# Layer 0: column blocks fetched in pairs, and another closing phase

**Trace summary.** The page is one execution under the profiler, slowest core; times in us unless marked ns, Lnnn a source line. Parts: engine busy times, 40 slices in busy tenths (PEclk is TensorE's granted clock), DMA queues, the critical chain, the costliest instruction groups (busy, mean ns, idle before and its releaser), DMA issues.

```text
span 539.6 us, 9229 instructions
## 1 busy us (share of the span) xinstructions
PE 497.9 (92%) x3158; PEld 455.4 (84%) x3158; DVE 347.8 (64%) x678; ACT 224.7 (42%) x337; POOL 132.2 (25%) x282
## 2 busy tenths in 40 slices
PE   2889799967999999999978999999999999999983
PEld 1889799967988888888866999999999999999971
DVE  1777688667966888888834545566665555555543
ACT  3666677655563434424413333343323333333310
POOL 1112111388412443443430010111111111111112
PEclk9999999997899999999999999999999999999976
DMA  8999999990046234234310222222212122222000
GB/s 297 346 365 315 332 339 342 410 383 5 1 162 229 96 139 155 86 147 155 109 48 0 80 79 87 89 89 87 83 30 77 73 87 87 87 87 89 10 11 22
DMA packets 37900, 77.13 MB, mean 143 GB/s; under 512 B 2032, under 2 KB 28912, under 8 KB 30960
## 3 DMA queue, kind: packets, MB, share of 16 engines
q1 hardware_dynamic: 37024, 74.86, 39.9%
q10 hardware_dynamic: 848, 1.90, 1.1%
HBM read 74.66 MB, written 2.10 MB: 142 GB/s over the span
## 4 chain that ended last, share of the span: by engine, by line
PE 71%; DMA 13%; DVE 5%; ACT 3%; POOL 3%; issue 2%; SPq 1%; POOLq 0%; DVEq 0%; ACTq 0%
PE psum L1129 21%; DMA raw<-adjT_dram 11%; PE psum L1286 6%; PE psum L1284 6%; PE psum L1285 6%; PE psum L1191 5%; PE psum L1193 5%; PE psum L1192 5%; PE psum L1272 5%; PE psum L1304 3%; DMA incidences<-adjT_dram 2%; DVE keyT_lo L719 2%; ACT keyT_hi L521 2%; POOL veps L452 1%; DVE stage L712 1%
## 5 line engine op out<-in xcount | busy, mean ns | idle before, releaser
L1129 PE MATMUL psum<-X,incidences 128*128 128x256 f32 x512 | 117.8, 379 | 0.0
L1129 PEld LDWEIGHTS psum<-X,incidences 128*128 128x128 f32 x512 | 94.0, 190 | 11.0
L1284 PE MATMUL psum<-opA_hi,part_hi 128*128 128x256 f32 x256 | 76.1, 297 | 0.0
L655 ACT ACTIVATE part_hi<-psum 128x512 fp32r<-128x512 f32 x64 | 36.5, 597 | 89.3 <-PE psum L1272 88.8
L1286 PE MATMUL psum<-opA_hi,part_lo 128*128 128x256 f32 x256 | 73.1, 285 | 0.0
L1285 PE MATMUL psum<-opA_lo,part_hi 128*128 128x256 f32 x256 | 73.1, 285 | 0.0
L1084 PE MATMUL psum<-opA_hi,keyT_hi 128*128 128x256 f32 x192 | 58.1, 303 | 8.9 <-DVE opA_lo L725 8.8
L436 POOL TENSOR_TENSOR veps<-mv,ln_eps 128x1 f32<-128x1 f32 x32 | 6.4, 200 | 227.5 <-DVE mv L747 227.5
L1191 PE MATMUL psum<-keyT_hi,q_hi 128*128 128x512 f32 x128 | 54.9, 429 | 0.0
L1088 PE MATMUL psum<-opA_hi,keyT_lo 128*128 128x256 f32 x192 | 54.9, 286 | 0.0
L1086 PE MATMUL psum<-opA_lo,keyT_hi 128*128 128x256 f32 x192 | 54.8, 286 | 0.0
(11 more groups left out here) (171 smaller groups left out, 1079.1 us busy)
## 6 DMA issues: line engine op xcount, KB each, us to landing
raw<-adjT_dram SPq DMA_DIRECT2D x16, 1024.0 KB, 4.8
raw<-adj_dram SPq DMA_DIRECT2D x16, 1024.0 KB, 4.9
raw<-adjT_dram SPq DMA_DIRECT2D x16, 768.0 KB, 7.6
X<-adj_dram SPq DMA_DIRECT2D x8, 1024.0 KB, 9.7
incidences<-adj_dram SPq DMA_DIRECT2D x8, 1024.0 KB, 10.2
X<-adjT_dram SPq DMA_DIRECT2D x2, 1024.0 KB, 10.0
X<-x_dram SPq DMA_DIRECT2D x2, 1024.0 KB, 13.8
incidences<-adjT_dram SPq DMA_DIRECT2D x2, 1024.0 KB, 13.6
```

The source lines that it names most:

```text
L1129: last = nc.tensor.matmul(acc_weighted[s], inc[s][:, j * P:(j + 1) * P], X[:, j, :], start=j == 0, stop=j == TILES - 1)
L1284: nc.tensor.matmul(attended, hi, opA_hi[:, j, :], start=j == 0, stop=False)
```

**Timings so far.**

| what | value |
|---|---|
| time, median of 3 runs | 539.71 us (536.92 to 541.8) |
| profiled execution, its own time | 541.52 us |
| profiled execution, span | 539.6 us |
| mean granted TensorE clock | 0.972 of full |
| PE busy | 497.9 us (92%) |
| DVE busy | 347.8 us (64%) |
| ACT busy | 224.7 us (42%) |
| POOL busy | 132.2 us (25%) |
| moved by DMA | 77.13 MB, 37900 packets, 28912 of them under 2 KB |

**Task.**

```python
def _L0_gnn_ref(x, adj_matrix, weight):
    n = adj_matrix.shape[0]
    deg = jnp.sum(adj_matrix, axis=1)
    dinv = (deg + 1.0) ** (-0.5)
    aug = dinv[:, None] * (adj_matrix + jnp.eye(n, dtype=adj_matrix.dtype)) * dinv[None, :]
    return jax.nn.relu(aug @ x @ weight)
...
x = _layernorm(x + _L0_gnn_ref(x, adj, L0_gnn_weight), axis=-1)
x = _layernorm(x + _L1_gnn_ref(x, adj), axis=-1)
x = _layernorm(x + _L2_gnn_ref(x, adj, adj, L2_gnn_Wq, ...), axis=-1)
x = _layernorm(x + _L3_gnn_ref(x, adj, L3_gnn_Wks, ...), axis=-1)
```

**Patch.** The adjacency columns of layer 0 are fetched for two j at once, into a buffer of two pairs: the transfers then have runs of 1 KB where they had 512 B. Columns 0 and 1 are still fetched singly. The input xT comes in five parts instead of four, the first of 256 KB instead of 512 KB, and the second is issued behind row tile 1 and column 1 instead of ahead of them. The buffer `stage` moves, the count's unused output goes to `part_lo`, and a constant is made by ScalarE instead of GpSimd. In the closing phase the residual sum is written into X itself and normed in place, GpSimd makes scale and shift for groups of 4, 4, 4, 2 and 2 tiles, VectorE adds the identity of the rest tiles in place of GpSimd, rcount is computed after the first group, and TensorE, ScalarE and VectorE take their work in another order.

```diff
+XT_PARTS = ((0, 2), (2, 4), (4, 8), (8, 12), (12, 16))
+NORM_GROUPS = ((0, 4), (4, 8), (8, 12), (12, 14), (14, 16))
...
+        with nc.sbuf_tensor("column_pairs", [P, 2, HELD, 2, P], F32) as column_pairs:
+            pass
...
+        def column_block(j):
+
+            return column_pairs[:, (j // 2) % 2, :, j % 2, :]
+
+        def column_landed(eng, j):
+
+            if j < 2:
+                eng.wait_ge(first_col_in[j], 16)
+            else:
+                p = j // 2
+                eng.wait_ge(col_in[p % 2], (p + 1) // 2 * 16)
...
-            def columns(j):
-
-                wait(sp, col_lo, j - 1)
-                sp.dma_start(raw[:, j % 2, 0:HELD * P].rearrange("p (t i) -> p t i", i=P),
-                             col_blocks[:, 0:HELD, j, :]).then_inc(col_in[j % 2], 16)
+            def first_columns(j):
+
+                sp.dma_start(column_block(j), col_blocks[:, 0:HELD, j, :]).then_inc(first_col_in[j], 16)
+
+            def column_pair(p):
+
+                wait(sp, col_lo, 2 * (p - 1))
+                sp.dma_start(column_pairs[:, p % 2, :, :, :].rearrange("p t j i -> p t (j i)"),
+                             col_blocks[:, 0:HELD, 2 * p:2 * p + 2, :].rearrange("p t j i -> p t (j i)"))\
+                    .then_inc(col_in[p % 2], 16)
 
             def transposed_rows(k):
 
-                cols = slice(k * BLK, (k + 1) * BLK)
+                cols = slice(XT_PARTS[k][0] * P, XT_PARTS[k][1] * P)
...
-            for j in range(TILES):
+            for j in range(2):
                 rows(j)
-                columns(j)
-                if j in (0, 3, 7):
-                    transposed_rows((j + 1) // 4 + 1)
+                first_columns(j)
+            transposed_rows(1)
+            for p in range(1, TILES // 2):
+                rows(2 * p)
+                column_pair(p)
+                rows(2 * p + 1)
+                if p in (1, 2, 4):
+                    transposed_rows({1: 2, 2: 3, 4: 4}[p])
             rest(0)
             rest(1)
...
+            sp.wait_ge(col_lo, TILES)
...
             pool.wait_ge(ident_in_sem, 16)
             for j in range(TILES):
+                if j == 0:
+                    degree(j)
                 if j < HELD:
                     add_ident(j)
-                degree(j)
-            for r in range(REST):
-                pool.wait_ge(rest_in[r], 16)
-                block = row_slot[r][:, (HELD + r) * P:(HELD + r + 1) * P]
-                nc.gpsimd.tensor_tensor(block, block, ident[:, :], ALU.add).then_inc(rest_ident, 1)
-
-            pool.wait_ge(degree_step, 1)
-            nc.gpsimd.tensor_tensor(rcount[:, :], count_safe[:, :], minus_half[:, :], ALU.pow)\
-                .then_inc(rcount_done, 1)
...
-            for u in range(TILES):
-                b = u % 4
-                pool.wait_ge(L0["mv"], u + 1)
-                nc.gpsimd.tensor_tensor(veps0[:, b, :], mv0[:, b, 1:2], ln_eps[:, :], ALU.add).then_inc(L0["veps"], 1)
-                pool.wait_ge(L0["veps"], u + 1)
-                nc.gpsimd.tensor_tensor(rstd0[:, b, :], veps0[:, b, :], minus_half[:, 0:1], ALU.pow)\
-                    .then_inc(L0["rstd"], 1)
-                pool.wait_ge(L0["rstd"], u + 1)
-                wait(pool, L0["xn"], u - 3)
-                nc.gpsimd.tensor_scalar(shift0[:, b, :], mv0[:, b, 0:1], rstd0[:, b, :], -1.0, ALU.mult, ALU.mult)\
-                    .then_inc(L0["shift"], 1)
+            def group_scale(g):
+
+                lo, hi = NORM_GROUPS[g]
+                part = slice(lo, hi)
+                mean, var = (mv0[:, part, k:k + 1].rearrange("p t o -> p (t o)") for k in range(2))
+                pool.wait_ge(L0["mv"], hi)
+                nc.gpsimd.tensor_tensor(veps0[:, part], var, ln_eps_row[:, part], ALU.add).then_inc(L0["scale"], 1)
+                pool.wait_ge(L0["scale"], 4 * g + 1)
+                nc.gpsimd.tensor_tensor(rstd0[:, part], veps0[:, part], minus_half[:, part], ALU.pow)\
+                    .then_inc(L0["scale"], 1)
+                pool.wait_ge(L0["scale"], 4 * g + 2)
+                nc.gpsimd.tensor_tensor(mean_rstd0[:, part], mean, rstd0[:, part], ALU.mult)\
+                    .then_inc(L0["scale"], 1)
+                pool.wait_ge(L0["scale"], 4 * g + 3)
+                nc.gpsimd.tensor_tensor(shift0[:, part], mean_rstd0[:, part], minus_one[:, part], ALU.mult)\
+                    .then_inc(L0["scale"], 1)
+
+            for g in range(len(NORM_GROUPS)):
+                group_scale(g)
+                if g == 0:
+                    pool.wait_ge(degree_step, 1)
+                    nc.gpsimd.tensor_tensor(rcount[:, :], count_safe[:, :], minus_half[:, :], ALU.pow)\
+                        .then_inc(rcount_done, 1)
...
-                wait(act, L0["xn"], u - 3)
-                nc.scalar.activation(sum0[u % 4], acc0[u], ACT.Relu, scale=dinv[:, u:u + 1]).then_inc(L0["relu"], 1)
-
-            def norm0(u):
-
-                act.wait_ge(L0["shift"], u + 1)
-                nc.scalar.activation(X[:, u, :], sum0[u % 4], ACT.Identity, bias=shift0[:, u % 4, :],
-                                     scale=rstd0[:, u % 4, :]).then_inc(L0["xn"], 1)
+                wait(act, L0["y"], u - 3)
+                nc.scalar.activation(branch[u % 4], acc0[u], ACT.Relu, scale=dinv[:, u:u + 1]).then_inc(L0["relu"], 1)
+
+            def norm_group(g):
+
+                act.wait_ge(L0["scale"], 4 * g + 4)
+                for u in range(*NORM_GROUPS[g]):
+                    nc.scalar.activation(X[:, u, :], X[:, u, :], ACT.Identity, bias=shift0[:, u:u + 1],
+                                         scale=rstd0[:, u:u + 1]).then_inc(L0["xn"], 1)
 
             rest_split_hi(0)
             rest_split_hi(1)
-            for u in range(TILES):
+            for u in range(8):
                 relu(u)
-                if u == 4:
-                    rest_split_hi(2)
-                if u == 6:
-                    act.wait_ge(rcount_done, 1)
-                    for k in range(2):
-                        head_diagonal(k, k)
-                if u == 8:
-                    rest_split_hi(3)
-                if u == TILES - 2:
-                    act.wait_ge(F["rows_ps"], 1)
-                    nc.scalar.activation(wq_rows[:, :, :], wq_rows_out, ACT.Copy).then_inc(F["wq_rows"], 1)
-                if u >= 2:
-                    norm0(u - 2)
-            norm0(TILES - 2)
-            norm0(TILES - 1)
+            norm_group(0)
+            rest_split_hi(2)
+            for u in range(8, HELD):
+                relu(u)
+            norm_group(1)
+            rest_split_hi(3)
+            relu(HELD)
+            act.wait_ge(rcount_done, 1)
+            for k in range(2):
+                head_diagonal(k, k)
+            relu(HELD + 1)
+            norm_group(2)
+            relu(HELD + 2)
+            norm_group(3)
+            relu(HELD + 3)
+            act.wait_ge(F["rows_ps"], 1)
+            nc.scalar.activation(wq_rows[:, :, :], wq_rows_out, ACT.Copy).then_inc(F["wq_rows"], 1)
+            norm_group(4)
...
             def columns_lo(j):
 
                 dve.wait_ge(col_hi, j + 1)
-                cols = slice(0, HELD * P)
-                nc.vector.tensor_tensor(keyT_lo[:, j % 2, cols], raw[:, j % 2, cols], f32(keyT_hi[:, j % 2, cols]),
-                                        ALU.subtract).then_inc(col_lo, 1)
+                hi, lo = (key[:, j % 2, 0:HELD * P].rearrange("p (t i) -> p t i", i=P) for key in (keyT_hi, keyT_lo))
+                nc.vector.tensor_tensor(lo, column_block(j), f32(hi), ALU.subtract).then_inc(col_lo, 1)
...
+            def rest_add_ident(r):
+
+                dve.wait_ge(rest_in[r], 16)
+                block = row_slot[r][:, (HELD + r) * P:(HELD + r + 1) * P]
+                nc.vector.tensor_tensor(block, block, ident[:, :], ALU.add).then_inc(rest_ident, 1)
+
             def rest_split_lo(r):
 
                 dve.wait_ge(rest_hi, r + 1)
+                if r == 0:
+                    dve.wait_ge(row_counted, TILES)
                 nc.vector.tensor_tensor(whole_lo[r], row_slot[r], f32(whole_hi[r]), ALU.subtract).then_inc(rest_lo, 1)
 
             for j in range(TILES):
...
             def sum_and_statistics(u):
 
-                b = u % 4
                 if u % (TILES // 2) == 0:
                     dve.wait_ge(x_in[u // (TILES // 2)], 16)
                 dve.wait_ge(L0["relu"], u + 1)
-                nc.vector.tensor_tensor(sum0[b], sum0[b], X[:, u, :], ALU.add).then_inc(L0["y"], 1)
+                nc.vector.tensor_tensor(X[:, u, :], branch[u % 4], X[:, u, :], ALU.add).then_inc(L0["y"], 1)
                 dve.wait_ge(L0["y"], u + 1)
-                nc.vector.bn_stats(stats0[:, b, :], sum0[b]).then_inc(L0["stats"], 1)
+                nc.vector.bn_stats(stats0[:, u, :], X[:, u, :]).then_inc(L0["stats"], 1)
                 dve.wait_ge(L0["stats"], u + 1)
-                wait(dve, L0["shift"], u - 3)
-                own_instruction(dve, dve_held)
```

(114 more changed lines are left out.)

**Predicted.** It took the kernel as bound by transfers where the change acts, TensorE close behind. Layer 1 starting near 134 us instead of 145.89 gained 12 us, less 1 us for clock lost later: 529 us, 80% range 522 to 537.

**Outcome.** Faster: a run takes 0.61% less time than it did.

The change took 535.38 us (median of 20 runs, 533.65 to 539.72), the kernel before 539.21 us in the same session (20 runs, 536.23 to 541.8). The ratio is 0.9939, 95% interval 0.9924 to 0.9954. That is a gain of 0.6%; by the medians it is 3.8 us (the ratios here are as recorded with the runs and are not quotients of the medians), where 10.7 us were forecast and a chance of 0.15 was given to anything within 1%; the time itself lies inside the range. The profiled execution of the kernel before lay near the upper end of its runs as well (541.52 us).

What follows compares the result with a forecast made beforehand.

Steps and rivals of the forecast that it cites:

- The transfers: Layer 0 column fetching: 1 KB runs save 0.6 us on each of 14 columns, 8 us; last rest tile lands near 102.
- Column 1 two us sooner: Start of the column stage: column 1, landing at 18.1 us, comes 2 us sooner with less ahead of it.
- TensorE's share of a column: Column stage: 38 matmuls of 0.125 us, 4.75 us a column, 76 us for 16, ending near 97 us.
- The closing phase: Between held sums and layer 1: waits of 5.0 and 2.5 us, with the lowered clock behind them, mostly go.
- the 9 us: Closing phase: allowance for new waits on VectorE, which splits the third and fourth rest tile between the statistics.
- the forecast start of layer 1 at 134 us: End of the closing phase: layer 1 starts near 134 us instead of 145.89, 12 us gained.
- The way to the other side: Closing phase: VectorE's order delays late rest tiles, TensorE's clock falls, the earlier start is lost: 543 us; chance of slower 0.05.
- All behind layer 1's start keeps its length: From layer 1 on: lengths stay, so the gain is what layer 1's start moves, less 1 us for clock lost later.

**Why the prediction was right in its direction and wrong in its size.**

**What happened.** The change gains 0.6% because the transfers of 1 KB runs are quicker, and it would have gained 1.6% if the closing phase (all that follows the 12 sums held in PSUM, up to layer 1) had been left as it was: with the new fetching alone the kernel took 531.21 us (ratio 0.9841), with the new closing phase alone 540.35 us (1.0016, no difference), with both 535.38 us (0.9939). The main cause of the small gain is where the new order puts the preparation of the weight folding. VectorE copies the turned weight out of PSUM only after the statistics of all 16 tiles; TensorE, done with the last rest sum (the last of the four output tiles summed afterwards) and the turning, waits 3.27 us for that copy with nothing else to do, and its granted clock falls to 0.50 (1.2 of 2.4 GHz) from about 133 to 146.6 us, under the folding (7.81 us instead of 3.85) and the first 32 matmuls of layer 1 (9.42 instead of 7.01). With only the turning put before the last rest sum and the copies before the last statistics, the changed kernel took 528.19 us (0.9802, four runs).

**The transfers: right.** The prediction gave the longer runs 0.6 us per column, 8 us in all. The rate in the column stage rose from 328 to 386 GB/s, so a row tile and a column (1.835 MB) take 4.75 instead of 5.59 us, 0.84 less, and the queues fall quiet some 8 us sooner (their share drops to 0.17 at 112 to 114 us, before to 0.43 at 120 to 122). That it is the length of the runs is shown: with the new fetching alone, but each pair split into two transfers of 512 B runs, the rate was 334 GB/s and the time 538.49 us instead of 531.21. The Trainium skill, in "DMA: Bandwidth & Descriptors", Specifications, puts the least size for line rate at 512 B and more; here runs of 512 B were clearly slower than runs of 1 KB, and the measurement decides.

**Column 1 two us sooner: right, and worth little.** The prediction had column 1 land 2 us sooner. It landed at 16.23 us instead of 18.11, but all that went of TensorE's waits there was one of 0.37 us, and the second pair, fetched as one transfer of 1.5 MB, brought a wait of 1.77 us, as the kernel before had at the same place (1.79 us). In both profiles of the change the clock fell to 0.50 behind it, for 3.4 us, which costs 1.7 us by estimate; in the kernel before it stayed at 1.00.

**TensorE's share of a column: mis-sized.** The prediction took 38 matmuls of 0.125 us, 4.75 us a column, and had the held sums done near 97 us. It also read "busy all the time" off four microseconds, 92 to 96; from 40 to 80 us TensorE was idle for 3.25 in the kernel before. The trace of the change shows 5.18 us a column with TensorE never idle: 36 matmuls of 0.12 us, and 0.87 us for the two fp32 matmuls that make x times the weight and that were counted like the others. Over 16 columns that is 7 us. The transfers got quicker than TensorE, so 8 us of transfer time became only 2.7 us on the path: the held sums end at 102.72 us instead of 105.46. That is 4.2 us of waits that went (4.6 instead of 8.8), less the clock behind the second pair.

**The closing phase: the step that failed.** The prediction said that the old waits of 5.0 and 2.5 us, with the lowered clock behind them, mostly go, and left 9 us for new waits on VectorE. The new waits were smaller than that, 2.7, 0.4 and 3.3 us, 6.4 together; but the 9 us counted waits only, and behind the last of them the clock took 4 us more in the folding and 2.4 us in the first tile of layer 1. So nothing was won there: 7.5 us of waits and some 4.4 us of lowered clock (an estimate from 5.4 us at half clock behind the wait of 5.0 and 3.4 us behind the wait of 2.5) gave way to 6.4 us of waits and 6.4 us of clock. In the kernel before, the weights were turned ahead of the last rest sum, and the folding followed that sum without a wait, at full clock. From the forecast start of layer 1 at 134 us to the measured 141.90 the terms are: 5.7 us from the held sums, 3.96 from the clock in the folding, 2.6 less than allowed from waits, and a rest under 1 us that was not taken apart.

**Wait or clock.** With 27 matmuls of no use in the wait, the copy still came as late, but the folding took 4.09 us and the first 32 matmuls 7.01 us, 6.1 us less than in the change. The Trainium skill, in "TensorE: Matmul & The Clock Gate", Part 1, has the same two states: half rate after idleness, full rate under load. The trace agrees with both levels, 0.50 and 1.00, and with the fall after idleness; but in the change the clock stayed at 0.50 for more than 12 us of work without a gap (134.09 to 146.6 us), and there the measurement decides. The median of that kernel, 533.44 us, fell by 2 us only, and its interval (0.9875 to 0.9934) overlaps that of the change, so how much of the loss the clock is in a typical run stays open. The mean granted clock of the runs leaves it open too: its median was 0.974 in the change, 0.977 with the matmuls in the wait, 0.983 with the turning and the copies moved ahead. Single profiles can't settle it, because the time from layer 1 on, the first tile's lowered clock taken out, differed by 3.7 us between them (390.2 to 393.9 us). That wait and clock together cost about 7 us is shown by the 528.19 us (7.2 less than 535.38; the profile of the change alone would say 9.6: 3.27 of wait, 3.96 and 2.41 of clock). Both intervals, 0.9752 to 0.9852 and 0.9924 to 0.9954, lie apart.

**The way to the other side.** The prediction named it: VectorE's new order holds back the late rest tiles and TensorE's clock falls. The clock fell, but at the copy before the folding and not at the rest tiles. TensorE did wait 2.7 us for the third of them and 0.4 us for the fourth, and in both profiles of the change the clock held at 1.00 behind these waits (with the turning and the copies moved ahead it fell to 0.50 there, and was back inside the rest sums). It took back part of the gain instead of all of it.

**All behind layer 1's start keeps its length: about right.** Apart from the 2.41 us of the first tile, the profile of the change reached the next common point of layer 1 (16 matmuls of another weight product) at 161.34 us and the kernel before at 162.93, and the spans differ by 1.7 us.

**What to carry to other kernels.**

Where transfers are made faster, first add up from the rows what the engine behind them needs for the same step, form by form (a plain fp32 matmul of 256 columns took 0.43 us here, one on the split fp32r operands 0.12): the gain ends there. When work is reordered at a seam between two stages, ask of each engine what its last item is and who waits for it; a small copy (0.67 us) at the end of a busy engine's list cost about 7 us, because TensorE waited for it with no other work in hand and its clock was down behind the wait. Test a change of two parts in two parts: one of them here was worth 1.6%; the other changed nothing by itself and, on top of the first, took 1% back.

**What the runs showed of the hardware that was not expected.**

- Doubling the runs of a strided read from 512 B to 1 KB raised the rate of the mixed stream from 328 to 386 GB/s, with the DMA engines' busy share near 1.0 in both: that share does not tell whether they work well.
- After a wait of 3.27 us TensorE worked at half clock for 12.6 us, through the folding and layer 1's first matmuls, and was busy all that time. With the fetching alone, after a wait of 4.33 us, it was back at 1.00 about 4 us after it had begun on the weights' turning and the last rest sum. How long the clock stays down cannot be read off the wait; why it differs was not tested.
- After one and the same wait in the column stage (1.77 to 1.82 us, near 40 us) the clock fell in both profiles of the change (0.71 and 0.50 in the next 4 us of the first) and stayed at 1.00 in the kernel before, with the fetching alone, and in the profile with the 27 matmuls further on, whose program is that of the change up to there. What decides is open.
